# A graph attention layer on one core: which comparisons VectorE makes, head by head, and who converts the first adjacency columns

**Profiler page.** How to read it: one execution, slowest core, us unless ns; L and a number is a source line. 1 busy time by engine, 2 the same in 40 slices (tenths; PEclk the granted TensorE clock), 3 DMA queues, 4 the chain that set the end, 5 groups by cost and what they waited for, 6 DMA issues and landing times.

```text
span 2058.8 us, 74726 instructions
## 1 busy us (share of the span) xinstructions
PE 1973.2 (96%) x33296; PEld 1945.9 (95%) x33296; DVE 1960.8 (95%) x2074; ACT 1968.6 (96%) x1982; POOL 186.2 (9%) x180
## 2 busy tenths in 40 slices
PE   7777999999999999999999999999999999999997
PEld 5567999999999999999999999999999999999997
DVE  3988999999999999999999999999999999999888
ACT  4699999999999999999999999999999999999996
POOL 0200100000020001000010000001010101101000
PEclk9989999999999999999999999999999999999999
DMA  8999999988888988889888979889888898734311
GB/s 299 355 392 368 284 281 271 268 250 254 237 261 230 284 240 237 250 251 281 244 247 255 260 231 267 243 248 276 256 244 232 264 266 236 221 91 129 86 54 43
DMA packets 289934, 498.59 MB, mean 242 GB/s; under 512 B 133008, under 2 KB 142224, under 8 KB 289616
## 3 DMA queue, kind: packets, MB, share of 16 engines
q1 hardware_dynamic: 285408, 477.96, 77.9%
q0 software_dynamic: 4080, 15.73, 2.1%
q10 hardware_dynamic: 128, 0.13, 0.0%
HBM read 438.83 MB, written 25.56 MB: 226 GB/s over the span
## 4 chain that ended last, share of the span: by engine, by line
ACT 58%; PE 16%; DVE 15%; issue 6%; DMA 3%; SPq 0%; DVEq 0%; POOL 0%; ACTq 0%; POOLq 0%
ACT big L553 55%; PE acc L1067 15%; DVE big L795 5%; DVE big L789 5%; DMA raw<-in_adj_dram 2%; ACT big L606 1%; DMA v_parts<-big 1%; ACT big L612 1%; DVE big L776 1%; PE acc L997 0%; DVE big L769 0%; DMA AT<-in_x_dram 0%; DVE AT L762 0%; DVE big L767 0%; PE acc L1007 0%
## 5 line engine op out<-in xcount | busy, mean ns | idle before, releaser
L1067 PE MATMUL acc<-big 128*128 128x130 f16 x32576 | 1866.8, 220 | 41.7 <-DVE big L795 24.0
L1067 PEld LDWEIGHTS acc<-big 128*128 128x128 fp8e4 x32576 | 1857.6, 98 | 51.1 <-issue 50.2
L553 ACT ACTIVATE big<-big,d_all 128x1024 int8<-128x1024 f32 x1744 | 1834.5, 1151 | 13.2 <-PE acc L1067 13.2
L789 DVE SCALAR_TENSOR_TENSOR big<-big,AT 128x1024 uint32<-128x1024 uint32 x512 | 622.0, 1215 | 35.2 <-ACT big L553 32.4
L795 DVE SCALAR_TENSOR_TENSOR big<-AT,big 128x1024 uint32<-128x1024 uint32 x512 | 622.6, 1216 | 2.7
L705 DVE TENSOR_SCALAR big<-raw 128x4096 uint8<-128x4096 int32 x112 | 257.1, 2296 | 0.0
L776 DVE TENSOR_SCALAR big<-big,d_all 128x1024 uint8<-128x1024 f32 x304 | 223.4, 744 | 0.0
L497 POOL TENSOR_TENSOR wden<-big,ab 128x16 f32<-128x16 f32 x31 | 71.3, 2300 | 833.5 <-DVE big L816 822.3
L712 DVE SCALAR_TENSOR_TENSOR big<-big 128x512 uint32<-128x512 uint32 x112 | 76.3, 681 | 0.0
L1027 PE MATMUL acc<-big 128*128 128x256 f32 x256 | 60.6, 398 | 1.1 <-DVE AT L762 1.1
L606 ACT ACTIVATE big<-acc 128x390 f32<-128x390 f32 (+1 forms) x96 | 43.7, 455 | 17.4 <-PE acc L1108 10.6
(11 more groups left out here) (70 smaller groups left out, 394.6 us busy)
## 6 DMA issues: line engine op xcount, KB each, us to landing
raw<-in_adj_dram SPq DMA_DIRECT2D x256, 1024.0 KB, 8.2
big<-v_parts SPq DMA_DIRECT2D x512, 260.0 KB, 7.2
v_parts<-big SPq DMA_DIRECT2D x16, 1040.0 KB, 9.1
big<-s_rows SPq DMA_DIRECT2D x32, 512.0 KB, 7.3
AT<-in_x_dram SPq DMA_DIRECT2D x16, 512.0 KB, 8.9
big<-in_x_dram POOLq DMA_DIRECT2D x8, 1024.0 KB, 6.5
out_dram<-big POOLq DMA_DIRECT2D x7, 1024.0 KB, 10.7
AT<-big SPq DMA_TRANSPOSE x112, 6.4
```

The lines of the kernel that those rows point to most:

```text
L553: return nc.scalar.activation(sgn[:, g % NB, :, b, :], sq[:, h % 2], ACT.Sign, bias=dflat[:, r:r + 1], scale=-1.0)
L789: nc.vector.scalar_tensor_tensor(out=word(sgn, g % NB), in0=word(sgn, g % NB), scalar=EDGE[g % 2], in1=edges(c, g), op0=ALU.bitwise_and, o ...
L1067: return nc.tensor.matmul(acc[:, k, o:o + 2 * VO], m[:, g % NB, t // 2, b, t % 2 * P:(t % 2 + 1) * P], Vr[:, v:v + 2 * VO], start=opens, s ...
```

**Old kernel.**

- time, median of 3 runs: 2060.19 us (2059.9 to 2061.34)
- the profiled execution: time, span: 2060.66 us, 2058.8 us
- TensorE busy: 1973.2 us (96%)
- VectorE busy: 1960.8 us (95%)
- ScalarE busy: 1968.6 us (96%)
- GpSimd busy: 186.2 us (9%)
- chain that ended last: ScalarE 58%, TensorE 16%, VectorE 15%, issue 6%, DMA 3%

**Task.**

```python
N, F, H, O = 8192, 256, 4, 64            # x: [N, F], adj: [N, N] int32
xt  = einsum('ni,hio->hno', x, W)
src = einsum('hnf,hf->hn', xt, a[:, :O])
dst = einsum('hnf,hf->hn', xt, a[:, O:])
e   = leaky_relu(src[:, :, None] + dst[:, None, :], 0.2)
e   = where(adj > 0, e, -inf)
h_prime = einsum('hij,hjf->hif', softmax(e, axis=2), xt)
out = layernorm(x + h_prime.transpose(1, 0, 2).reshape(N, H * O))
```

**Modification.**

`scalar_blocks` gets other counts. Comparisons that VectorE makes in a pass, by head:

| chunk | before | after |
|---|---|---|
| first | 4, 4, 4, 4 | 0, 7, 7, 7 |
| second to seventh | 9, 10, 9, 10 | 10, 9, 9, 10 |
| last | 15, 15, 15, 15 | 15, 15, 15, 15 |

ScalarE makes the rest of the 64 blocks of a pass. `BY_SCALAR` shrinks from units 1 to 11 to units 1 to 7: the first columns of units 8 to 11 are converted by VectorE (L689) instead of ScalarE (L567), as those of units 12 to 15 already were. `compared` and `compared_ahead` give the counts of comparisons that the masks wait for, and follow.

```diff
-        BY_SCALAR = range(1, HALF + 4)
+        BY_SCALAR = range(1, HALF)
...
         def scalar_blocks(g, h, first=False, last=False):
             if first:
-                return B - 1 if g % 4 == 3 else B
-            return B - g % 2 - (g in (7, 11)[:1 + h % 2]) if not last else B if g == 0 else B - 1
+                return B if h == 0 or g % 4 < 3 else B - 1 if g == NG - 1 else B - 2
+            return B - g % 2 - (g in (7, 11)[:1 + (h % 3 == 0)]) if not last else B if g == 0 else B - 1
...
         def compared(g, h, first, last):
             if first:
-                return h * NQ + (g + 1) // 4
+                return (h - 1) * NQ + (g + 1) // 4 if h else 0
             return h * (NG - 1) + g if last else h * HALF + (g + 1) // 2

         def compared_ahead(c):
-            return (c - 1) * H * HALF + H * NQ
+            return (c - 1) * H * HALF + (H - 1) * NQ
```

**Effect.** New time over old: 0.9926, so faster.

The changed kernel takes 2045.28 us (median, 2044.33 to 2047.63), the kernel before, timed beside it, 2060.51 us. The ratio is 0.9926, 95% interval 0.9913 to 0.9939: about 15.2 us or 0.74% faster.

The account below looks back on a forecast made before the run. The prediction saw three nearly balanced engines, with the bound changing by pass. Savings of 6.4 + 1 + 5.5, about 13 us, of which 11.5 were kept, gave 2048.7 us, range 2042.5 to 2057 us.

Parts of the forecast that it names:

- The later passes of the first chunk: Passes two to four of chunk one: three blocks each go from ScalarE to VectorE, saving 1.3, 2.6 and 2.5 us, about 6.4.
- the second pass: First chunk: three more comparisons bring VectorE to about 62.1 us against ScalarE's 60.3, so the pass saves 1.3 us.
- The limit on VectorE: Passes two to four of chunk one: VectorE would need about 62.1, 60.8 and 59.9 us, ScalarE 60.3, 60.3 and 59.3.
- The first pass: First chunk: conversions move to VectorE, comparisons to ScalarE; ScalarE about minus 6.2 us, VectorE plus 2.5; only 1 us counted.
- The middle chunks: One sign less in the first head, one comparison less in the second: 1.1 us a chunk, for five chunks 5.5 us.
- the second head: Middle chunks: the chain runs through VectorE there, and the change takes one comparison (0.75 us) from it.
- The second chunk: It gains nothing from the new order, as its first head has no normalisations.
- The discount of 1.5 us for transfers: Of about 13 us, 11.5 kept: transfers, busy 0.96 to 0.99 in the first chunk, can take some back.
- The strongest way to the other side, 2062.7 us: Transfers limit the first chunk, VectorE's later conversions delay loads by 2.5 us, middle chunks only swap waits; slower 0.04.

**Why the prediction was right, and where a term was off.**

The prediction was 2048.7 us, between 2042.5 and 2057; the kernel took 2045.28 us, 15.2 us less than before. A pass is one head of one chunk of output rows; for each of its 64 blocks either ScalarE makes a sign or VectorE a comparison, and VectorE then makes masks from them for TensorE. Direction and mechanism were right in the main, and the measured terms add up: alone, the later passes of the first chunk gave 8.4 us, the middle chunks 7.1, the first pass 1.4 (its interval includes none), some 16.8 in all against 15.2 measured together, within what the runs scatter. Several terms were off, in both directions, so that the sum came as near as it did is in part luck.

**The main cause.** ScalarE's signs, 1.04 us each, were the sole path through passes two to four of the first chunk: 97.2% of the chain there, the path that one gets by following each step back to what released it. Three signs fewer in each shortened them from 63.4, 63.4 and 62.4 us to 60.3, 60.6 and 59.9, 8.4 us in all, and 8.6 us when these comparisons alone were changed. The second cause is the order in the middle chunks, where VectorE's comparisons by head went from nine, ten, nine, ten to ten, nine, nine, ten: a sign moved away from the head in which ScalarE also normalises brings 1.0 us, and its return in the next head costs 0.1 to 0.4, since VectorE's masks had shared in holding that head up; the third head gains 0.5. That is 1.3 us in each of five chunks, the same with the old first chunk.

**The later passes of the first chunk: mis-sized, 6.4 us forecast, 8.4 measured.** The step that failed is the second pass. The prediction added three comparisons to VectorE's 59.85 us there, came to 62.1 us, and let VectorE set the pass, a saving of 1.3 us. The pass took 60.3 us, a saving of 3.1 us, the full 3 x 1.04 us of ScalarE. VectorE was busy for 59.21 us in it, not 62.1: the passes are cut where ScalarE begins to read out a pass's sums, and with four mask buffers between the engines VectorE need not do the work of a pass between these marks. Counted by their starts, VectorE had three comparisons more between the two marks but one group's two masks fewer, 30 in place of 32: it came to the mark one group less ahead, and that is 2 x 1.14 us. A comparison was also priced too high, for back to back VectorE's next instruction begins 0.66 us behind it, not 0.75. With both, 59.85 + 3 x 0.66 - 2 x 1.14 makes 59.6 us. In the changed kernel the chain ran through ScalarE's signs alone until 304 us, through the second pass and half of the third; only then did VectorE and TensorE enter it. The third and fourth passes came out near the forecast (60.6 and 59.9 us, forecast 60.8 and 59.9).

**The limit on VectorE was right in kind.** With ten comparisons instead of seven the three passes take 61.0 to 63.3 us and VectorE is busy up to 62.99 us of 63.20. The kernel is about 3.5 us slower than with seven by the medians; the intervals of the two ratios overlap, but in the traces too chunk one ends 2.2 us later.

**The first pass: 1 us forecast, 0.1 measured.** ScalarE's busy time fell from 52.12 to 42.97 us, yet the pass is as long to 0.1 us. Before, ScalarE converted four units itself between signs; now it waits 8.2 us for TensorE's transposition of one of these units, and behind that lie VectorE's conversion and the transfer. After that wait it makes four signs in every group, as VectorE makes no comparison there. Changed alone, this part gave a ratio of 0.9995 (0.9985 to 1.0004).

**The middle chunks: 1.1 us a chunk forecast, 1.3 measured.** The first head gave its 1.04 us as forecast. The step that failed is the second head. The prediction let the chain run through VectorE there and took a comparison from it to save up to 0.75 us; but ScalarE's signs were 55.6% of that chain before, and with one sign more they are 98.8% of it, and the head lost 0.1 to 0.4 us. The gain came in the third head (0.5 us), whose counts are the same, so it was luck that the sum for these chunks came out. In the fourth chunk VectorE has no gap in the third head, before and after, and begins 32 masks in it instead of 33, for with one comparison less in the second head it made 32 masks there instead of 30. That the third head is shorter for this reason is an inference from the counts, not tested alone. The order ten, nine, ten, nine in these chunks, with the same total and the first chunk as before, agrees with it: its third head, with one comparison more, was still 0.3 us shorter. As a whole it gave 1.0003 (0.9994 to 1.0013): the fourth head lost the 1.0 us that the first gained.

**The second chunk: nothing forecast, 0.4 us lost.** The loss comes in the second head, and with only the comparisons of the first chunk's later passes changed that pass lost the same 0.4 us. VectorE runs without a gap through the second chunk's first three passes, and in the second head it begins 32 masks, before 30: it makes up the group that it had lost in the first chunk. That the one causes the other is an inference. The reason given for a gain of nothing, that ScalarE has no normalisations in the first head, does not hold: with the order of the middle chunks changed alone that head was 0.8 us shorter.

**The discount of 1.5 us for transfers was not needed.** The DMA share, the mean busy share of the 16 DMA engines, in the first chunk's later passes rose from 0.96 to 0.99 up to 1.01 to 1.02, and the passes were shorter all the same.

**The strongest way to the other side, 2062.7 us, did not come about.** It needed the loads to be delayed by VectorE's later conversions. They were issued earlier instead: the last load of the first pass went out at 193.6 us in place of 195.1.

**What to carry to other kernels.**

Where several engines are level over the span, cut the trace into passes and find for each pass which engine the chain goes through; an instruction moved off that engine is worth its back-to-back time, until the receiving engine is full, which shows as the chain running through it. Put the shiftable work by the fixed work of each pass: the engine with side work in a pass gets less of it there. Do not add durations to an engine's busy time in one short window when buffers let it run ahead or behind; sum over several passes, and treat even that as a bound.

**What the runs showed of the hardware that was not expected.**

The DMA share is no gauge of a limit near 1: it stood at 0.99 before and at 1.01 and 1.02 after, in passes that were 3 us shorter, with no wait for a transfer recorded in them. The Trainium skill, page "Perfetto Trace Analysis", section "Identifying the Most-Contended Engine", says that occupancy misleads for the 16 DMA engines; this trace agrees.

In these traces the records of neighbouring instructions overlap on ScalarE and VectorE, so a recorded duration is longer than what an instruction takes from its engine. A sign is recorded with 1.15 to 1.22 us in the mean, and the next begins 1.04 us after it; a comparison on VectorE is recorded with 0.74 us, and the next instruction begins 0.66 us after it; a mask is recorded with 1.22 us, and the next begins 1.14 us after it. So what a moved instruction costs or brings is read from the distance of two starts in a stretch without a gap.
